# Two feed-forward stages: the fp32 down projection becomes three products of rounded halves and rests

### What does this kernel compute?

```
h = _layernorm(x) * (1 + cb) + sb
# layer 1, INTER = 704
g = (h @ gate_w.T) * gate_s;  u = (h @ up_w.T) * up_s
x = x + gb * ((silu(g) * u) @ down_w.T * down_s)
# layer 2, DIM_HIDDEN = 1024
x = x + gb * ((silu(h @ w_gate.T) * (h @ w_up.T)) @ w_down.T)
```

### What does the change do?

The down projection's weights are multiplied by the gate once, on GpSimd, in place (in layer 1 by the gate times `down_s`). ScalarE then rounds them into fp32r halves, and GpSimd subtracts for their rests. Each full block of `hid` is rounded on ScalarE and its rest taken on VectorE, one unit behind; halves and rests lie in a ring of FULL + 3 slots. The down projection of a full block is three fp32r products in place of one fp32 product. The 64-row block of layer 1 stays one fp32 product. VectorE adds the down tile straight to x, without the product with the gate.

```diff
             def down(c):
-                pe.wait_ge(s["hid_done"], units_before + NF * (c + 1))
+                pe.wait_ge(s["wd_rest"], wd_before + FULL)
+                pe.wait_ge(s["wd_gated"], gated_before + scaled + NF)
                 for j in range(4):
                     i = 4 * c + j
                     if i >= 2:
-                        pe.wait_ge(s["gated"], TILES_BEFORE + i - 1)
-                    for f in range(NF):
-                        m = sizes[f]
-                        last = pe.matmul(OUT[i % 2], hid[0:m, c, f, j * P:j * P + P], wd[0:m, f, :],
-                                         start=(f == 0), stop=(f == NF - 1))
+                        pe.wait_ge(s["added"], TILES_BEFORE + i - 1)
+                    for f in range(FULL):
+                        if j == 0 and f in (0, FULL - 1):
+                            pe.wait_ge(s["hid_rest"], halves_before + FULL * c + (FULL - 1 if f == 0 else FULL))
+                        for at, (mh, mw) in enumerate(((0, 0), (0, 1), (1, 0))):
+                            last = pe.matmul(OUT[i % 2], hid_parts[mh][:, (FULL * c + f) % SLOT, j * P:j * P + P], wd_parts[mw][:, f, :],
+                                             start=(f == 0 and at == 0), stop=(f == NF - 1 and at == 2))
+                    if FULL < NF:
+                        if j == 0:
+                            pe.wait_ge(s["hid_done"], units_before + NF * (c + 1))
+                        last = pe.matmul(OUT[i % 2], narrow[0:sizes[-1], c, j * P:j * P + P], wd[0:sizes[-1], FULL, :],
+                                         start=False, stop=True)
...
+            def round_hid(n):
+                c, f = UNITS[n]
+                if f < FULL:
+                    act.wait_ge(s["hid_done"], units_before + n + 1)
+                    if FULL * c + f == SLOT:
+                        act.wait_ge(s["downed"], TILES_BEFORE + 4)
+                    act.activation(hid_parts[0][:, (FULL * c + f) % SLOT, :], whole[:, (FULL * c + f) % 2, :], ACT.Copy).then_inc(s["hid_rounded"], 1)
...
             for n, (c, f) in enumerate(UNITS):
+                if c == 0 and f < FULL:
+                    act.wait_ge(s["wd_gated"], gated_before + scaled + f + 1)
+                    act.activation(wd_parts[0][:, f, :], wd[:, f, :], ACT.Copy).then_inc(s["wd_rounded"], 1)
...
                 act.activation(sil[0:m, n % 2, :], ps[0:m, 2 * (n % 2), :], ACT.Silu,
                                scale=scales[0:m, 0, f:f + 1] if scaled else 1.0).then_inc(s["silued"], 1)
+                if n:
+                    round_hid(n - 1)
+            round_hid(len(UNITS) - 1)
...
         def _(pool):
+            row = core.gate[:, 1, :]
+            pool.wait_ge(core.arena_in, 16 * norm.layer)
+            if scaled:
+                pool.tensor_tensor(gate_row[:], row, down_s[:], ALU.mult).then_inc(s["wd_gated"], 1)
+                pool.wait_ge(s["wd_gated"], gated_before + 1)
+                row = gate_row[:]
+            for f, m in enumerate(sizes):
+                pool.tensor_tensor(wd[0:m, f, :], wd[0:m, f, :], row[0:m], ALU.mult).then_inc(s["wd_gated"], 1)
+            for f in range(FULL):
+                pool.wait_ge(s["wd_rounded"], wd_before + f + 1)
+                pool.tensor_tensor(wd_parts[1][:, f, :], wd[:, f, :], wd_parts[0][:, f, :],
+                                   ALU.subtract).then_inc(s["wd_rest"], 1)
             for i in range(TILES):
                 norm.root(pool, i)
...
+            def hid_rest(n):
+                c, f = UNITS[n]
+                if f < FULL:
+                    dve.wait_ge(s["hid_rounded"], halves_before + FULL * c + f + 1)
+                    dve.tensor_tensor(hid_parts[1][:, (FULL * c + f) % SLOT, :], whole[:, (FULL * c + f) % 2, :], hid_parts[0][:, (FULL * c + f) % SLOT, :],
+                                      ALU.subtract).then_inc(s["hid_rest"], 1)
...
                     dve.wait_ge(s["downed"], TILES_BEFORE + i + 1)
-                    dve.tensor_tensor(gated[:, i % 2, :], OUT[i % 2], row, ALU.mult).then_inc(s["gated"], 1)
-                    dve.wait_ge(s["gated"], TILES_BEFORE + i + 1)
-                    dve.tensor_tensor(x[:, i, :], x[:, i, :], gated[:, i % 2, :], ALU.add).then_inc(s["added"], 1)
+                    dve.tensor_tensor(x[:, i, :], OUT[i % 2], x[:, i, :], ALU.add).then_inc(s["added"], 1)
...
                 hidden_unit(n)
+                if n:
+                    hid_rest(n - 1)
                 if n == NF + 1:
                     add(0)
+            hid_rest(len(UNITS) - 1)
             for i in range(4):
                 norm.scale(dve, i)
             add(1)
```

More of the change, by code:

```diff
@@ L92, in __init__ @@
         self.ffn_sems = {key: self.sem("ffn_" + key) for key in
-                         ("upped", "silued", "hid_done", "downed", "gated", "added",
-                          "rounded", "rest_done")}
+                         ("upped", "silued", "hid_done", "downed", "added",
+                          "rounded", "rest_done", "hid_rounded", "hid_rest",
+                          "wd_gated", "wd_rounded", "wd_rest")}
     def use_layer(self, layer):
@@ L1999, in swiglu @@
     FULL = hidden // P
+    SLOT = FULL + 3
+    halves_before = run * CHUNKS * (704 // P)
+    wd_before = run * (704 // P)
+    gated_before = run * (1 + len(range(0, 704, P)))
     ITEMS = ["h0"] + list(range(FULL)) + ["h1"]
-    rests_before = parts_before + 1
+    rests_before = parts_before
     UNITS = [(c, f) for c in range(CHUNKS) for f in range(NF)]
@@ L2009, in swiglu @@
         sil = core.sb("sil", [P, 2, BANK], F32, ctx)
-        hid = core.sb("hid", [P, CHUNKS, NF, BANK], F32, ctx)
-        gated = core.sb("gated", [P, 2, D], F32, ctx)
+        whole = core.sb("hid", [P, 2, BANK], F32, ctx)
+        narrow = core.sb("hid_last", [P, CHUNKS, BANK], F32, ctx)
+        hid_parts = [core.sb(f"hid_part{m}", [P, SLOT, BANK], F32R, ctx) for m in range(2)]
+        wd_parts = [core.sb(f"wd_part{m}", [P, FULL, D], F32R, ctx) for m in range(2)]
         h_parts = [core.sb(f"h_part{m}", [P, KT, TOKENS], F32R, ctx) for m in range(2)]
@@ L2112, in _ @@
         def _(dve):
-            row = core.gate[:, 1, :]
             mod.spread(dve)
             dve.wait_ge(core.arena_in, 16 * norm.layer)
[L2116 to L2119, removed]
             def rest(at):
@@ L2134, in hidden_unit @@
                 m = sizes[f]
+                out = whole[0:m, (FULL * c + f) % 2, :] if f < FULL else narrow[0:m, c, :]
+                if f < FULL and FULL * c + f >= 2:
+                    dve.wait_ge(s["hid_rest"], halves_before + FULL * c + f - 1)
                 dve.wait_ge(s["silued"], units_before + n + 1)
                 if scaled:
-                    dve.scalar_tensor_tensor(out=hid[0:m, c, f, :], in0=ps[0:m, 2 * (n % 2) + 1, :],
+                    dve.scalar_tensor_tensor(out=out, in0=ps[0:m, 2 * (n % 2) + 1, :],
                                              scalar=scales[0:m, 1, f:f + 1], in1=sil[0:m, n % 2, :],
@@ L2140, in hidden_unit @@
                 else:
-                    dve.tensor_tensor(hid[0:m, c, f, :], ps[0:m, 2 * (n % 2) + 1, :], sil[0:m, n % 2, :],
+                    dve.tensor_tensor(out, ps[0:m, 2 * (n % 2) + 1, :], sil[0:m, n % 2, :],
                                       ALU.mult).then_inc(s["hid_done"], 1)
+            def hid_rest(n):
[4 more added lines that the diff above has]
+                                      ALU.subtract).then_inc(s["hid_rest"], 1)
             def add(c):
```

### What does the profiler show before the change?

How to read it: one execution, slowest core, us unless ns; L and a number is a source line. 1 busy time by engine, 2 the same in 40 slices (tenths; PEclk the granted TensorE clock), 3 DMA queues, 4 the chain that set the end, 5 groups by cost and what they waited for, 6 DMA issues and landing times. The chain is left out here.

```text
span 1535.6 us, 24984 instructions
## 1 busy us (share of the span) xinstructions
PE 1339.1 (87%) x8756; PEld 1114.3 (73%) x8756; DVE 1029.1 (67%) x2252; ACT 775.8 (51%) x1852; POOL 271.8 (18%) x434
## 2 busy tenths in 40 slices
PE   5999999999999769238999999999799899899426
PEld 4899998998998644227998889888676466688115
DVE  4567767767767674457778777877644488543784
ACT  3566656656655414036666666666532355522611
POOL 2211111111110116744212212221101000000000
PEclk8999999999999788659999999999989999899758
DMA  5000000000000363120000000001110200000000
GB/s 203 14 15 15 15 15 15 15 15 15 8 1 23 105 264 113 47 76 25 8 8 19 8 25 8 1 2 63 42 62 1 93 1 1 15 0 0 28 0 28
DMA packets 15643, 54.22 MB, mean 35 GB/s; under 512 B 3046, under 2 KB 5774, under 8 KB 14369
## 3 DMA queue, kind: packets, MB, share of 16 engines
q1 hardware_dynamic: 12448, 46.91, 8.6%
q0 software_dynamic: 3072, 5.72, 1.2%
HBM read 51.10 MB, written 4.19 MB: 36 GB/s over the span
## 5 line engine op out<-in xcount | busy, mean ns | idle before, releaser
L530 PE MATMUL acc<-pt,v 128*128 128x256 f32 (+1 forms) x960 | 140.7, 288 | 1.7 <-DVE att L789 1.7
L500 PE MATMUL acc<-k,q 128*128 128x512 f32 (+3 forms) x576 | 124.6, 343 | 0.0
L647 ACT ACTIVATE pt<-acc 128x512 fp32r<-128x512 f32 (+1 forms) x192 | 87.2, 489 | 72.1 <-PE acc L513 70.1
L530 PEld LDWEIGHTS acc<-pt,v 128*128 128x128 f32 x960 | 121.7, 190 | 2.1 <-DVE att L789 2.1
L181 ACT ACTIVATE ht<-acc,modc 128x128 f32<-128x128 f32 x128 | 48.6, 454 | 139.4 <-PE acc L171 138.8
L1720 ACT ACTIVATE wmod<-acc,nmax 128x128 f32<-128x128 f32 (+5 forms) x96 | 69.3, 722 | 94.6 <-DVE nmax L1899 94.6
L635 ACT ACTIVATE ht<-acc,nmax 128x128 f32<-128x128 f32 (+7 forms) x128 | 95.2, 744 | 38.5 <-DVE nmax L767 35.7
L156 POOL TENSOR_TENSOR rstd<-veps,half_neg 128x1 f32<-128x1 f32 x64 | 36.4, 570 | 432.1 <-DVE veps L150 432.0
L480 PE MATMUL acc<-h_part,qk_part 128*128 128x512 f32 x384 | 102.8, 404 | 4.9 <-DVE h_part L805 4.9
L500 PEld LDWEIGHTS acc<-k,q 128*128 128x128 f32 x576 | 96.2, 189 | 12.7
L777 DVE TENSOR_TENSOR pt<-acc,pt 128x512 fp32r<-128x512 f32 (+1 forms) x192 | 99.6, 547 | 8.2 <-ACT pt L647 8.2
(11 more groups left out here) (406 smaller groups left out, 3262.7 us busy)
## 6 DMA issues: line engine op xcount, KB each, us to landing
wmod<-in_wmod SPq DMA_DIRECT2D x4, 1536.0 KB, 6.9
wexp<-in_l_wexp SPq DMA_DIRECT2D x8, 768.0 KB, 20.1
arena<-in_l_wo SPq DMA_DIRECT2D x2, 2048.0 KB, 11.8
picked<-in_l_wexp SPq DMA_DIRECT2D x5, 768.0 KB, 12.7
early<-in_l_wqk SPq DMA_DIRECT2D x14, 257.0 KB, 2.6
arena<-in_arena SPq DMA_DIRECT2D x1, 3072.0 KB, 12.7
arena<-in_arena SPq DMA_DIRECT2D x1, 2310.0 KB, 8.5
wlast<-in_l_wexp SPq DMA_DIRECT2D x3, 768.0 KB, 6.1
```

The source lines that it names most:

```text
L500: pe.matmul(S[u % 2][:, c:e], q[b][mq][:, i * P:i * P + P], k[b][mk][:, c:e], start=(mq + mk == 0), stop=(mq == 1 and e < n))
L530: last = pe.matmul(V[:, at:], v[h % 3][mv][:, j, :], pt[d % 2][mp][:, j, at:], start=(j + mv + mp == 0), stop=(mv == 1 and j == 2 * a + 1))
L647: act.activation(pt[d % 2][0][:, 4 * c:4 * c + m, u % 2 * P:u % 2 * P + P], T[at % 2][:, 0:m * P].rearrange("p (t d) -> p t d", t=m), ACT. ...
```

### What were the times without the change?

| what | value |
|---|---|
| time, median of 3 runs | 1539.48 us (1538.77 to 1540.23) |
| the profiled execution's own time | 1537.3 us |
| its span | 1535.6 us |
| TensorE busy / weight loads | 87% / 73% of the span |
| VectorE / ScalarE / GpSimd busy | 67% / 51% / 18% |
| mean granted TensorE clock | 0.932 of full speed |
| L2067, the down products, both stages | 52.3 us in 224 records |
| L2048, the gate and up products in fp32r | 74.5 us in 312 records |

### What was predicted before the run?

TensorE was taken to set the pace in both stages. Cheaper products (5.7 us, or 7 us) and the stage ends (about 1.1 us) summed to 7 to 8 us, giving 1531.8 us, range 1528.5 to 1536.5.

### Faster or slower?

The edit hardly moved the run time (-0.49%).

The changed kernel takes 1531.99 us (median of 5 runs, 1530.78 to 1532.46) against 1539.48 us before: a ratio of 0.9951, 95% interval 0.9936 to 0.9965. That is 7.5 us, 0.5% faster. The profiled execution has a span of 1529.1 us in place of 1535.6 us, at a mean granted clock of 0.929.

A forecast was written before the change was run, and what follows sets the result against it.

The forecast's parts named there:

- the price of the products: Down projection: three fp32r products (0.37 us) for one fp32 product (0.426 us), 104 blocks and tiles, 5.7 us gained.
- The size of that term: Down projection gain over 104 full blocks and tiles: 5.7 us, or 7 us if one fp32r product takes 0.12 us.
- The ends of the stages: Last chunks and tails of both stages: layer 1 earlier, layer 2 later, one VectorE operation less; about +1.1 us together.
- The step that missed: Layer 2's last chunk starts later, behind the last but one block's rest on VectorE, some 0.69 us more.
- The rival: Roundings crowd ScalarE and VectorE; each of 28 units makes TensorE wait 0.4 us, 11 us, time 1543 us; slower 0.07.

### Why was the prediction right in its sum, and where one step missed?

The forecast was 1531.8 us, faster by 7 to 8 us; measured were 1531.99 us and 7.5 us.

**The main cause is the price of the products.** The down projection of a full block and tile was one fp32 product of 0.426 us on TensorE (32 of them in 13.62 us), and is three fp32r products of 0.1199 us each (96 in 11.51 us), 0.360 us. TensorE had no gap between its groups there, so such a chunk wins the difference in full. Over 104 blocks and tiles, 0.066 us each come to 6.9 us. With fp32 products put back alone, and all the copies and subtractions for halves and rests still made and waited for, the kernel took 1537.32 us, 7.4 us more than the changed kernel's 1529.88 us on the same chip.

**The size of that term** was put at 5.7 us with 0.124 us for one product, and at 7 us with 0.12 us. The first price came from twelve products of another stage, read from the start of the next group; the second was the one that held.

**The ends of the stages** were put at a gain of 1.1 us in all: about 1 us where layer 1 starts its last chunk early, 0.42 us at each stage's tail, and a loss of 0.69 us where layer 2 starts its last chunk late. The traces have 0.79 us (2.26 us won in wait and last chunk, less the 1.47 us that the same products win in the first chunk), 0.46 us at each tail, and a wait longer by 0.76 us.

**The step that missed is the price of layer 2's wait.** It was counted as the delay alone. TensorE waited 2.17 us in place of 1.41 us, and about a microsecond after its products started again the granted clock fell from 1.00 to 0.50 for some 3.4 us. The last chunk therefore won only 0.87 us, where the first chunk of the same products won 2.11 us: 1.24 us lost, more than the delay itself. With the last but one block's rounding and rest moved ahead of the last unit, the wait was 0.25 us, the clock stayed at 1.00, the last chunk took 12.83 us in place of 14.14 us, and the kernel took 1526.27 us, 3.6 us less than the changed kernel on that chip.

**The number itself is in part luck.** The loss by the clock did not show in the total. By the traces the products (6.9 us), the ends (0.95 us with the longer wait) and the clock (-1.24 us) come to 6.6 us, where the forecast had 7.7 us; the medians lie 7.5 us apart, with an interval of 5.4 to 9.9 us, and 9.0 us apart on the chip of the experiments. The products, won at the better of the two prices given, made up for part of the clock's loss; what is left lies inside that interval.

What sets off the fall is settled only in part. It came in both profiles of the changed kernel, behind 2.17 us of waiting. It did not come behind 0.25 us of waiting, in one profile, nor behind the same 2.17 us with fp32 products put back, in one profile. That does not show that the kind of product counts, because the moment of the fall is not tied to the wait: it came 1.1 us after the wait's end in one profile of the changed kernel and 1.4 us after it in the other. The Trainium skill, TensorE: Matmul & The Clock Gate, What's actually happening, says that the gate gives TensorE 1.2 or 2.4 GHz by how busy it has been, and that the window it looks at runs free of the program. The trace agrees on the two levels, 1.00 and 0.50 of full speed, and on a moment that moves against the program. So the same wait with two outcomes can also come from where it lay in time. The traces speak for that: the granted clock changes only at evenly spaced moments in each of them, and an estimate that counts on from the changes nearby puts such a moment inside the wait with fp32 products, 0.79 us before its end, but puts none into the last 1.97 us of the wait in either profile of the changed kernel. No run here changes the place of the wait alone, so the cause of the fall stays open between the two.

**The rival was that the roundings crowd ScalarE and VectorE so that TensorE waits in every unit**, for 1543 us. TensorE's first ten units of layer 2 took 28.03 us after and 28.15 us before, so nothing of it happened. It was closer than forecast, though: VectorE was expected to be busy for some 2.2 us of a unit's 2.7 us, and had 0.21 us of idle time left, since its rests of weights ran into GpSimd's work (below).

**The gate's move is worth too little for the times to show.** It takes eight VectorE products out of each stage, but only the last lies on the path. Alone in the kernel before it left 1538.43 us against 1538.89 us, a ratio of 0.9996 (0.9987 to 1.0006); its trace has the same 0.46 us less at each stage's tail as the changed kernel, 0.9 us in all.

### What carries over to other kernels?

Take the price of a product from the distance between the starts of groups, at the width that will be used: three fp32r products of 256 columns cost 0.360 us here and one fp32 product 0.426 us, so the split pays where TensorE has no gaps and the halves can be made beside it. Put the rounding and rest that the last chunk needs ahead of the last unit, not one unit behind as in steady state: that one reordering was worth 3.6 us here, beside 9.0 us for the whole change on the same chip. And price a new wait of TensorE with the granted clock behind it, not by its length alone.

### What did the hardware show that was not expected?

The clock fell after TensorE had been busy again for a microsecond or more, not during the wait: 1.00 in the 2.15 us of waiting, 0.97 in the 1.18 us after it, then 0.50. In the second profile of the same kernel it stayed at 1.00 for 1.12 us behind the wait and then fell.

VectorE and GpSimd slowed each other. Of two subtractions that overlapped in layer 1's stage, the one that began first kept its time, in both profiles of the changed kernel (timeline of the first):

```profile
1137.46 0.68 DVE L2187 TENSOR_TENSOR hid_part<-hid,hid_part 128x512 fp32r<-128x512 f32 x1
1137.58 1.16 POOL L2147 TENSOR_TENSOR wd_part<-arena,wd_part 128x256 fp32r<-128x256 f32 x1 [1.64 <-ACT wd_part L2120]
...
1140.30 0.74 POOL L2147 TENSOR_TENSOR wd_part<-arena,wd_part 128x256 fp32r<-128x256 f32 x1 [1.56 <-ACT wd_part L2120]
1140.41 1.18 DVE L2187 TENSOR_TENSOR hid_part<-hid,hid_part 128x512 fp32r<-128x512 f32 x1
```

The subtraction for two pieces of weights (two VectorE operations of 128x256) took 0.76 us in the kernel before, and 1.14 us where GpSimd subtracted at the same time; GpSimd's own subtraction took 1.09 us there, and 0.74 us in a unit where the two subtractions hardly met. At the start of layer 1's stage, two VectorE copies of 128x128 took 1.48 us beside GpSimd's multiplications, against 0.36 us before. The Trainium skill, SBUF — State Buffer, Who interferes with whom, says that the two share a pair of SBUF ports, held by one of them for a whole instruction. The trace agrees in kind. The VectorE operations that stretched here read and write SBUF alone. In layer 2's first unit VectorE's product out of PSUM ran beside GpSimd's subtraction for 0.34 us, and both kept their times, 0.69 and 0.74 us. TensorE did not wait for any of it.
